# Projecting and routing the first batch within the attention loop of a macaron block

### Which function is being tuned?

```python
# x: (2, 1024, 128); 16 heads of 64; 8 experts, top 2, F = 512
x = x + 0.5 * ffn(layernorm(x))
x = x + attn(layernorm(x))
x = x + 0.5 * ffn(layernorm(x))

def attn(z):
    q, k, v = (z @ w @ fc + b for ...)          # 16 heads, 64 wide
    attn = softmax(q @ k.T / 8)
    return (attn @ v) @ fco_w + fco_b

def ffn(x):
    logits = x @ gate_w
    top_w, top_idx = top_k(logits, 2)           # softmax over the two
    h = gelu(x @ w1[e] + b1[e])                 # for the chosen experts
    return sum(top_w * (h @ w2[e] + b2[e]))
```

### Which lines change?

After head 16, the first head of batch 1, all engines but GpSimd turn to the projection of batch 0's eight tiles. TensorE first waits until the head's exponentials and maxima have been read, and resumes when the eight tiles have been added to x. Batch 0's third norm, its turning, its logits, its routing and its weights are placed in heads 24 to 31, which stand unrolled. GpSimd's two norms go to VectorE. After the last head only batch 1 is projected, and GpSimd scatters part 2 in that time. The logits, the routing and the slots of part 3 stand aside within the blocks of part 2, and part 3's loads and weights come later. Banks, router buffers and the split norms of batch 0 get places of their own.

```diff
+        ROOTS_IN, NORMS_IN, TURNS_IN, LOGITS_IN, ROUTER_IN, GAP_IN, COUNT_IN = 24, 25, (26, 27), 28, (28, 29), 30, 31
+        ALONE = 24
...
-        def run_heads(eng, head):
+        def run_heads(eng, head, between):
...
+            head(H, 0, (0, 1, 1, 1))
+            between()
+            head(H + 1, 1, (1, 1, 1, 1))
+            with eng.Fori(H // 2 + 1, ALONE // 2) as p:
+                head(2 * p, 0, (1, 1, 1, 1))
+                head(2 * p + 1, 1, (1, 1, 1, 1))
+            for h in range(ALONE, NH):
+                head(h, h % 2, (1, 1, 1, 1), last=h == NH - 1)
...
-                    sp.wait_ge(o_turned, 2 * NT)
+                    sp.wait_ge(o_turned, NT)
...
-                        if part == 0 and g == 3:
+                        if part == 0 and g == (3, 9)[k]:
                             load_blocks(PARTS * k + 1)
...
-            run_heads(pool, head)
-
-            for g in range(2):
-                ln_norm(2, g)
+            run_heads(pool, head, lambda: None)
+
             scatter(2)
             scatter(3)
...
+                    if s == 1 and isinstance(h, int):
+                        if h == ROOTS_IN:
+                            for g in range(2):
+                                ln_root(2, g)
+                        if h in TURNS_IN:
+                            ln_high(2, TURNS_IN.index(h))
+                        if h == GAP_IN:
+                            gap_exp(2)
...
+            run_heads(act, head, lambda: project_batch(0))
+            act.wait_ge(wcol_ready, 6)
+            project_batch(1)
             ln_root(2, TG - 1)
-            gap_exp(2)
-            ln_high(2, TG - 2)
+            ln_high(2, 2)
             ln_high(2, TG - 1)
-            gap_exp(3)
             blocks(2)
             blocks(3)
+            gap_exp(3)
...
+                    if s == 1 and isinstance(h, int):
+                        if h in TURNS_IN + (LOGITS_IN, COUNT_IN):
+                            pe.wait_ge(head_ready, HALVES * h - 1)
+                        if h in TURNS_IN:
+                            turn_ln(2, TURNS_IN.index(h))
+                        if h == LOGITS_IN:
+                            logits(2)
+                        if h == COUNT_IN:
+                            count(2)
...
+            def project_batch(b):
+
+                first = b * JB
+                turn_heads(first, 0)
+                for n in range(first, first + JB, 2):
+                    turn_heads(n + 1, 1)
+                    project(n, 0)
+                    if n + 2 < first + JB:
+                        turn_heads(n + 2, 0)
+                    project(n + 1, 1)
+
+            def early_project():
+
+                u_ = HALVES * (H + 1) - 1
+                pe.wait_ge(head_ready, HALVES * H)
+                pe.wait_ge(exp_done, STEPS * (H + 1))
+                pe.wait_ge(smax_red, TPG * (u_ + 3))
+                pe.wait_ge(q_lo, u_ + 4)
+                pe.wait_ge(maxrows_ready, u_ + 2)
+                project_batch(0)
+                pe.wait_ge(o_added, JB)
+
+            run_heads(pe, head, early_project)
+            for t in range(STEPS - LAG, STEPS):
+                values(NH - 1, BATCH - 1, t)
+            pe.wait_ge(head_ready, UNITS)
+            project_batch(1)
+            pe.wait_ge(o_added, NT)
+            turn_ln(2, 2)
             turn_ln(2, TG - 1)
-            logits(3)
-            count(3)
-            blocks(2)
+            blocks(2, aside=((0, lambda: logits(3)), (6, lambda: count(3))))
             blocks(3)
...
+                    if isinstance(h, int) and h == NORMS_IN and s in (0, STEPS // HALVES):
+                        ln_norm(2, s * HALVES // STEPS)
+                    if s == 1 and isinstance(h, int):
+                        if h in TURNS_IN:
+                            ln_low(2, TURNS_IN.index(h))
+                        if h in ROUTER_IN:
+                            router(2, (ROUTER_IN.index(h),))
+                        if h == COUNT_IN:
+                            slots(2)
+                            weights(2)
...
+            run_heads(dve, head, lambda: project_batch(0))
+            normalise(UNITS - 1, NH - 1, 1)
+            project_batch(1)
             ln_norm(2, TG - 1)
-            router(2)
-            slots(2)
-            ln_low(2, TG - 2)
+            ln_low(2, 2)
             ln_low(2, TG - 1)
-            weights(2)
-            router(3)
-            slots(3)
+            blocks(2, aside=((2, lambda: router(3, (0,))), (4, lambda: router(3, (1,))), (7, lambda: slots(3))))
+            blocks(3)
             weights(3)
-            blocks(2)
-            blocks(3)
```

More of the change, by code:

```diff
@@ L73, in macaron_block @@
         w1h, w1l, w2h, w2l = ([sb(f"{n}{f}", [P, E * P], F16) for f in range(FB)] for n in ("w1h", "w1l", "w2h", "w2l"))
+        early_xh = sb("early_xh", [P, SEQ], F16)
+        early_xl = sb("early_xl", [P, SEQ], F16)
         brow = sb("brow", [P, F + D], F16)
@@ L147, in macaron_block, with router_views @@
         zeros = view(7232, 512)
[L148 to L153, removed]
+        def router_views(at):
+            three = [view(at + i * NT * E, NT * E).rearrange("p (n e) -> p n e", e=E) for i in range(3)]
+            sel = view(at + 384, PICKS * NT * E).rearrange("p (r n e) -> p r n e", r=PICKS, e=E)
+            placed = view(at + 640, PICKS * PT * E).rearrange("p (r n e) -> p r n e", r=PICKS, e=E)
+            grid = [view(at + 768 + i * E * E, E * E).rearrange("p (a e) -> p a e", e=E) for i in range(3)]
+            slot32 = view(at + 960, PICKS * PT).rearrange("p (r n) -> p r n", r=PICKS)
+            passed = view(at + 1024, NB * (E - 1)).rearrange("p (b e) -> p b e", e=E - 1)
+            return *three, sel, placed, *grid, slot32, passed
+        ROUTER_AT = [512, 512, 3104, 512]
         g32 = [view(2048 + 512 * i, 512) for i in range(2)]
@@ L187, in macaron_block @@
         maxrows = [sb(f"maxrows{i}", [TPG, P], F16) for i in range(2)]
-        oh = [view(1024 * i, 512, F16) for i in range(2)]
-        ol = [view(1024 * i + 512, 512, F16) for i in range(2)]
+        oh = [view(3104 + 1024 * i, 512, F16) for i in range(2)]
+        ol = [view(3104 + 1024 * i + 512, 512, F16) for i in range(2)]
         x_in = [sem(f"x_in{i}") for i in range(TG)]
@@ L202, in macaron_block @@
         bias_turned, bias_ready = sem("bias_turned"), sem("bias_ready")
-        stats_ready, var_ready, sd_ready, rstd_ready, xn_ready, xn_pool, xn_turned, xh_ready, xl_ready = (
-            sem(n) for n in ("stats_ready", "var_ready", "sd_ready", "rstd_ready", "xn_ready", "xn_pool", "xn_turned",
+        stats_ready, var_ready, sd_ready, rstd_ready, xn_ready, xn_turned, xh_ready, xl_ready = (
+            sem(n) for n in ("stats_ready", "var_ready", "sd_ready", "rstd_ready", "xn_ready", "xn_turned",
                              "xh_ready", "xl_ready"))
@@ L245, in macaron_block, with xh_of, xl_of @@
         DVE_SPLITS = (2, 10, 13)
-        STATS_AT, ROOT_AT, TURN_AT = (2, 4, 6), (3, 5, 7), (4, 6)
-        POOL_NORMS = ((2, 0), (2, 1))
-        DVE_NORMS = [(n, g) for n in range(3) for g in range(TG) if (n, g) not in POOL_NORMS]
+        ROOTS_IN, NORMS_IN, TURNS_IN, LOGITS_IN, ROUTER_IN, GAP_IN, COUNT_IN = 24, 25, (26, 27), 28, (28, 29), 30, 31
+        ALONE = 24
         def ln_bank(n, g):
+            if n == 2:
+                return bank[(0, 0, 7, 1)[g]]
             return bank[6 + g % 2]
+        def xh_of(n, g):
+            return early_xh[:, g * TGW:(g + 1) * TGW] if n == 2 and g < 2 else xh[:, g * TGW:(g + 1) * TGW]
+        def xl_of(n, g):
+            return early_xl[:, g * TGW:(g + 1) * TGW] if n == 2 and g < 2 else xl[:, g * TGW:(g + 1) * TGW]
         def eight_heads(m, n):
@@ L274, in logit_bank, with count_bank, turned_bank, out_bank @@
         def logit_bank(i):
-            return bank[5] if i < PARTS else bank[0]
+            return bank[(5, 5, 0, 7)[i]]
+        def count_bank(i):
+            return bank[(4, 4, 0, 7)[i]]
+        def turned_bank(i, c):
+            return bank[2 + 2 * i + c]
+        def out_bank(i):
+            return bank[6 + i][:, 0:D]
         def u_bank(i):
@@ L284, in extra @@
             return duo[(c + k) % 2]
-        def run_heads(eng, head):
+        def run_heads(eng, head, between):
             head(0, 0, (0, 0, 0, 0))
             head(1, 1, (0, 0, 0, 0))
[L290 to L298, removed]
+            with eng.Fori(1, H // 2 - 1) as p:
+                head(2 * p, 0, (0, 0, 0, 0))
+                head(2 * p + 1, 1, (0, 0, 0, 0))
+            head(H - 2, 0, (0, 0, 0, 1))
+            head(H - 1, 1, (0, 0, 1, 1))
+            head(H, 0, (0, 1, 1, 1))
[6 more added lines that the diff above has]
+                head(h, h % 2, (1, 1, 1, 1), last=h == NH - 1)
         def upto(most, n):
@@ L454, in _, with scatter_tile @@
             pool.memset(brow[:, :], 0.0).then_inc(brow_zeroed, 1)
[L456 to L462, removed]
+            def scatter_tile(i, t, r):
```

(152 more changed lines are left out.)

### What did one profiled run look like?

How to read it: one execution, slowest core, us unless ns; L and a number is a source line. 1 busy time by engine, 2 the same in 40 slices (tenths; PEclk the granted TensorE clock), 3 DMA queues, 4 the chain that set the end, 5 groups by cost and what they waited for, 6 DMA issues and landing times.

```text
span 950.1 us, 30730 instructions
## 1 busy us (share of the span) xinstructions
PE 802.4 (84%) x11729; PEld 551.3 (58%) x11729; DVE 682.6 (72%) x1184; ACT 535.1 (56%) x1007; POOL 609.1 (64%) x589
## 2 busy tenths in 40 slices
PE   1179997269999999999999999999999996099960
PEld 1179996125555555555555555555555786099960
DVE  6845467578788888888878888888887677345552
ACT  2366464146666666666666666666666543066730
POOL 3870244518888888888888888888888411750714
PEclk9999898579999999999999999999999997589985
DMA  9643121000000000000000000000000000142222
GB/s 255 181 148 99 40 67 51 20 0 3 3 2 0 0 0 0 0 0 1 2 3 3 3 1 0 0 0 0 0 0 2 2 2 2 63 141 79 75 68 57
DMA packets 50957, 32.59 MB, mean 34 GB/s; under 512 B 5448, under 2 KB 48624, under 8 KB 50880
## 3 DMA queue, kind: packets, MB, share of 16 engines
q1 hardware_dynamic: 46784, 23.10, 8.9%
q0 software_dynamic: 4096, 8.40, 2.9%
HBM read 17.00 MB, written 14.42 MB: 33 GB/s over the span
## 4 chain that ended last, share of the span: by engine, by line
PE 80%; POOL 7%; DVE 6%; issue 3%; DMA 2%; ACT 2%; POOLq 0%; ACTq 0%; SPq 0%; DVEq 0%
PE bank L1053 12%; PE bank L1052 12%; PE bank L1065 8%; PE duo L1040 7%; PE bank L1067 7%; PE bank L1069 7%; POOL sorted_in L472 4%; POOL heads L485 3%; PE bank L832 3%; PE bank L740 2%; PE bank L739 2%; PE bank L741 2%; PE duo L1018 2%; PE duo L1019 1%; PE bank L1115 1%
## 5 line engine op out<-in xcount | busy, mean ns | idle before, releaser
L1456 DVE TENSOR_REDUCE tilemax<-duo 128x1 f16<-128x1024 f32 x256 | 301.5, 1221 | 54.8 <-PE duo L1040 53.9
L526 POOL TENSOR_TENSOR work<-work 128x512 f16<-128x512 f32 x190 | 213.5, 1137 | 41.4 <-ACT work L704 41.4
L704 ACT ACTIVATE work<-bank 128x512 f32<-128x512 f32 x256 | 152.8, 597 | 94.4 <-PE bank L1053 94.4
L1053 PE MATMUL bank<-work,keys_h 128*128 128x512 f16 x512 | 194.2, 379 | 0.0
L1052 PE MATMUL bank<-work,uk 128*128 128x512 f16 x512 | 193.9, 379 | 0.0
L526 POOL TENSOR_TENSOR plow<-xl 128x512 f16<-128x512 f32 x126 | 142.4, 1152 | 45.0 <-ACT xl L704 45.0
L485 POOL DMA_INDIRECT heads<-sorted_out,slot x64 | 64.8, 1013 | 130.1 <-DMA sorted_out<-work 111.8
L1065 PEld LDWEIGHTS bank<-work 128*128 128x128 bf16 x1024 | 95.7, 97 | 44.5 <-issue 21.3
L1065 PE MATMUL bank<-work 128*128 128x65 f16 x1024 | 120.7, 193 | 0.0
L1067 PE MATMUL bank<-work 128*128 128x64 f16 x1024 | 120.7, 195 | 0.0
L1069 PE MATMUL bank<-work 128*128 128x65 f16 x1024 | 119.4, 191 | 0.0
(11 more groups left out here) (229 smaller groups left out, 2374.4 us busy)
## 6 DMA issues: line engine op xcount, KB each, us to landing
heads<-sorted_in SPq DMA_DIRECT2D x44, 128.0 KB, 2.5
sorted_out<-work SPq DMA_DIRECT2D x44, 128.0 KB, 1.9
heads<-ffn_w SPq DMA_DIRECT2D x8, 512.0 KB, 7.3
sorted_in<-work SPq DMA_DIRECT2D x24, 128.0 KB, 2.1
x<-attn_z SPq DMA_DIRECT2D x4, 256.0 KB, 4.4
sorted_in<-heads,slot POOLq DMA_INDIRECT x64, 2.2
heads<-sorted_out,slot POOLq DMA_INDIRECT x64, 2.5
work<-maxrows SPq DMA_DIRECT2D x64, 1.0 KB
```

The source lines that it names most:

```text
L526: pool.tensor_tensor(plow[s % RING], prob[s % RING], hi, ALU.subtract).then_inc(plow_pool, 1)
L704: act.activation(prob[s % RING], bank[2 + s % 2][:, :], ACT.Exp, scale=SCALE).then_inc(exp_done, 1)
L1053: pe.matmul(bank[2 + s % 2][:, :], keys_h[:, k], q2[i][:, t], start=False, stop=True).then_inc(st_done, 1)
L1456: dve.tensor_reduce(tilemax[c][:, n:n + 1], extra(c, n + n // 2), AX.X, ALU.max).then_inc(smax_red, 1)
```

### How fast was the old version?

| | us |
| --- | --- |
| time, median of 3 runs (948.0 to 952.45) | 950.16 |
| the profiled execution | 951.85 |
| its span | 950.1 |
| TensorE busy | 802.4 (84%) |
| VectorE busy | 682.6 (72%) |
| GpSimd busy | 609.1 (64%) |
| ScalarE busy | 535.1 (56%) |

### What was predicted before the run?

TensorE was taken to bound the attention, nothing steadily behind it. Minus 51 behind the attention, plus 34 inside, plus 1 in the blocks, 2 for a late load: minus 14, giving 936 us, range 923 to 947.

### Faster or slower?

Change in run time: -0.62%.

The changed kernel took 944.78 us (median of 8 runs, 943.92 to 946.08) against 951.27 us for the kernel before (median of 8 runs): a ratio of 0.9938, interval 0.9925 to 0.9952. It is faster by 0.6%, about 6.5 us, where 14 were forecast.

What follows compares the result with a forecast made beforehand.

Steps and rivals of the forecast that it cites:

- the early projection: Inside the attention: batch 0's eight projection tiles add 18 us, plus about 7 for draining, starting and refilling the pipeline.
- The term that failed: Attention heads: VectorE's some 12 us of new work mostly fits 2.9 us spare per head, costing 5; TensorE's own adds 3.5.
- strongest case for the other side: VectorE's new work wholly on the attention's path, 12 us not 5, plus late scatters: about 955 us; slower given 0.08.
- the gap of 12 us before the last part's blocks: Part of the slower case: late scatters of batch 1 open 12 us before blocks(3).
- The spare time: VectorE has 2.9 us to spare in each of seven attention heads, taken as room for some 12 us.
- The gap behind the attention: Between the end of attention and the blocks: 79.2 us shrinks to about 28, minus 51.
- Routing of batch 1 beside the blocks: In blocks(2): batch 1's logits and serial routing add about 4 us, a clock that stays up returns about 3.
- a late load: Around the second layer's blocks: 2 us allowed for a load that comes late.
- a better clock: In blocks(2): the clock, 0.92 there after the gap, should stay up and return about 3 us.

### Why was the prediction wrong?

The forecast was 936 us, 14 us less than before. Measured were 944.78 against 951.27, a ratio of 0.9938. The direction was right and most terms were near; one term was mis-sized, and it ate half of the gain. Two others came out better than forecast by about 4 us each, which was luck and hid part of the miss.

**Main cause.** The work of batch 0 that was put into the last eight attention heads (square roots, norms, turns, logits, routing, slots, weights) cost 21.5 us there, where 8.5 were forecast: from head 24 on to the last normalise it took 163.14 us, against 141.65 before. The two stretches, changed kernel and kernel before (length, busy time and instructions of TensorE, its weight loads, VectorE, ScalarE and GpSimd, granted clock, DMA share, GB/s):

```profile
631.23:794.37 163.14, 148.35 (x2208) 87.20 (x2205) 131.54 (x185) 98.26 (x180) 115.28 (x108) 0.98 0.01 2
610.43:752.08 141.65, 141.39 (x2159) 83.43 (x2156) 114.50 (x142) 93.48 (x173) 117.38 (x107) 1.00 0.00 1
```

With that work taken out of the heads and put in series behind the last one, the early projection left in place, the heads took 141.64 us again, the work itself 15.3, and the kernel 938.96 us, a ratio of 0.9879 to the kernel before. With the projection of batch 0 put behind the last head too, it took 938.72 us. So nothing that the change moved into the attention was hidden there on balance; the whole gain, and 6 us more than was kept, comes from the order behind the last head, where batch 0's scatters run beside batch 1's projection and batch 1 is routed beside the blocks.

**The term that failed.** The prediction gave VectorE about 12 us of new work, set it against 2.9 us to spare in each of seven heads, and charged only 5 us for it, with 3.5 more for TensorE's own new work. Of the 21.5 us, 14.5 are TensorE standing idle (14.8 us in the stretch, 0.3 before), and 7.0 are its longer busy time: its new work, and stretches at a lower clock. Its strongest case for the other side, that VectorE's new work falls wholly onto the attention's path, came true, and beyond its 12 us; the gap of 12 us before the last part's blocks, which it added, came to 2.9. Neither the spare time nor the length of VectorE's work was what the prediction took it for.

- *The spare time was an average.* VectorE's timeline shows its instructions in the order of the program, with a short wait in several places of a head. Four norms at the start of a half stood ahead of its first maxima, which started that much later, and TensorE waited for them, 2.10 and 1.64 us in the two halves. Over all these heads it waited 8.9 us on maxima and 2.6 us on a split that stood behind slots and weights. The head with the norms took 22.40 us instead of 16.96. Computing them twice made it 28.51 us; spreading them as one a half over four heads made all eight cost 0.8 us, and the kernel took 940.27 us (ratio 0.9889). Small pieces do fit; four in a row do not. A lone norm was also shorter there, and that run does not part the two.
- *The work was longer beside GpSimd.* The groups by line, with count, busy us and mean ns, for VectorE in the heads of the changed kernel (the norms, two operations of the routing, the maxima's own):

```profile
L1515 DVE TENSOR_REDUCE tilemax<-duo 128x1 f16<-128x1024 f32 x56 | 65.9, 1220 | 13.5 <-PE duo L1074 13.5
...
L1243 DVE TENSOR_SCALAR heads<-x,mv,rstd 128x128 f32<-128x128 f32 x8 | 5.7, 770 | 0.1
...
L1333 DVE TENSOR_TENSOR work<-work,falling 128x64 f32<-128x64 f32 x2 | 1.2, 594 | 0.1
...
L1334 DVE TENSOR_REDUCE first<-work 128x8 f32<-128x64 f32 x2 | 0.4, 220 | 0.1
```

and for the same instructions put behind the last head, where GpSimd was busy for 1.1 of 15.3 us:

```profile
L1229 DVE TENSOR_SCALAR heads<-x,mv,rstd 128x128 f32<-128x128 f32 x8 | 2.2, 340 | 0.1
...
L1319 DVE TENSOR_TENSOR work<-work,falling 128x64 f32<-128x64 f32 x2 | 0.4, 224 | 0.1
...
L1320 DVE TENSOR_REDUCE first<-work 128x8 f32<-128x64 f32 x2 | 0.4, 220 | 0.1
```

A norm went from 340 to 770 ns, a multiplication of the routing from 224 to 594, a reduction stayed at 220. Over all groups the new work adds up to about 19 us of VectorE in the heads and about 10 behind them. In an undisturbed head GpSimd was busy for 14 of 17 us. One trace alone shows the same, in head 28 of the changed kernel (start us, length us):

```profile
719.28 2.03 POOL L555 TENSOR_TENSOR work<-work 128x512 f16<-128x512 f32 x2
720.53 0.86 DVE L1331 TENSOR_TENSOR work<-work,top 128x64 f32<-128x64 f32 x1
721.43 0.23 DVE L1333 TENSOR_TENSOR work<-work,falling 128x64 f32<-128x64 f32 x1
722.94 1.04 POOL L555 TENSOR_TENSOR work<-work 128x512 f16<-128x512 f32 x1 [1.62 <-ACT work L731]
```

VectorE's first instruction took 0.86 us and ended about when GpSimd's pair did; the next, of the same shape and with GpSimd idle, took 0.23. That GpSimd's instructions are what stretches them is read from these traces; no run took GpSimd alone away.

The Trainium skill, "SBUF — State Buffer", section "Who interferes with whom", states that a Vector instruction with two inputs in SBUF contends with a GpSimd instruction that reads SBUF, that one in a two-port mode, which a tensor_scalar can enter, contends with GpSimd too, with the shared port pair going to whichever issues first for its whole instruction, and that a tensor_reduce on trn2 never takes part. The trace agrees with which of these lengthen and which do not: 594 against 224 ns with both inputs in SBUF, 770 against 340 for the tensor_scalar of the norms, 220 and 220 for the reduction.

**The early projection.** The prediction charged 25 us for eight tiles of projection inside the attention. They cost 20.3 us there, as one half head took 27.78 us instead of 7.48, and about 1.1 more over the heads from there to head 24. Behind the last head they took 20.8 us. TensorE is busy for all 16.96 us of an undisturbed head, so its work can be moved in but not hidden.

**The gap behind the attention.** The prediction left 28 us between the last head and the blocks, of 79. It became about 24 us, so taking off 51 us was about right, and 4 us too little: batch 0's scatters run beside batch 1's projection. It is the step that pays, and it needs nothing inside the attention.

**Routing of batch 1 beside the blocks.** Expected were 3 us on balance: 4 for logits and routing, 2 for a late load, less 3 for a better clock. From the first blocks to the end it took 124.8 us instead of 118.9, 5.9 more. The chain shows the serial slots on VectorE at 837 to 840 us, and TensorE idle for 2.9 us before the last part's blocks: its scatters ended at 862.3 us, and the loads of its blocks were issued from 864.3 on. The clock was granted at 0.96 in both parts' blocks, where it had been 0.92 and 1.00.

In sum: minus 55.2 behind the attention, plus 5.9 in the blocks, plus 42.3 in the attention (20.3 + 1.1 + 21.5, less 0.6 that the heads ahead of it began earlier) makes minus 7.0, the difference of the spans. Against the forecast the work in the heads was 13.0 us over and the blocks 2.9; the early projection was 3.6 us under, and the gap behind the attention 4 us shorter.

### What carries over to other kernels?

Spare time of an in-order engine, read as an average, is not room for a chain: look at what stands behind each insertion in that engine's order, and put in no more at once than the wait just there. Price an instruction by a row where the same neighbours are busy; the same norm was 340 ns in a quiet tail and 770 ns beside a busy GpSimd. And moving work of an engine into a stage that this same engine bounds gained nothing here (eight tiles of projection took 20.3 us inside and 20.8 outside); before hiding something there, try the new order with the work left outside.

### What did the runs show of the hardware that was not expected?

A short wait inside the attention was followed by a lower clock. In the head with the norms TensorE stood for 2.10 us on the maxima, until 663.27 us. The stages around it in the changed kernel:

```profile
658.95:663.40 4.45, 2.35 (x35) 1.20 (x33) 4.41 (x8) 1.79 (x3) 3.88 (x4) 1.00 0.00 0
663.50:666.80 3.30, 3.30 (x31) 2.05 (x30) 2.18 (x3) 1.55 (x3) 0.02 (x1) 0.50 0.00 0
666.90:670.17 3.27, 3.27 (x48) 1.82 (x47) 2.45 (x4) 1.79 (x3) 2.68 (x3) 1.00 0.02 5
```

The granted clock was 0.50, the 1.2 GHz level, while TensorE worked without a gap, and then full again; two like 128x512 matmuls started 0.41 us apart at 665.03 us, where they had been 0.22 apart at 659.77. Another wait on the maxima, of 3.02 us until 743.79 us, left the clock at 1.00.
